# Cross attention's first projections moved into the last self batch, that batch's end moved into the first cross batch, and a fused sum and running minimum for the self scores

## The chip, the cores and the metric

The kernel runs on one core of a Trainium2 chip. The metric is the device time of one execution in microseconds. Three timed executions of the kernel before gave 1744.26, 1123.92 and 1106.73 us, so the median is 1123.92 us. The profiled execution took 1115.16 us.

## The reference, cut to what matters

One decoder layer over 16 batches of 112 tokens of width 256, with 16 heads of 16. Each sublayer takes a layer norm of the stream and adds its result to it.

```python
def self_attn(hs):                        # hs = layernorm(x)
    scores = q @ k.T * SCALE              # 112 x 112 for each of the 16 heads
    esc = eq @ ek.T * SCALE * decay
    attn = softmax(scores + 0.5 * esc)    # subtracts each row's largest score
    mixed = v + 0.3 * a * cos(p) * sup + 0.3 * a * sin(p) * roll(sup, 1)
    res = hs + (attn @ mixed) @ Wo.T + bo
    return layernorm(res) * ln_g + ln_b
def cross_attn(query, ctx):               # ctx: 375 rows of 192 for each batch
    attn = softmax(q @ k.T * SCALE)       # 112 x 375 for each of the 16 heads
    return (attn @ v) @ Wo + bo
x = x + self_attn(layernorm(x))
x = x + cross_attn(layernorm(x), ctx)
x = x + experts(layernorm(x))             # 8 experts, the best 2 of each token
```

Batches do not depend on each other until the experts, where tokens are sorted by expert.

## The kernel before, in words

Five engines run five programs written by hand, each strictly in its written order, and they meet only at semaphores. The order of the work is therefore the order of the code in each engine's block. PE multiplies, DVE (VectorE) and ACT (ScalarE) read PSUM and write SBUF, POOL (GpSimd) works in SBUF alone, SP issues most transfers.

**Self stage.** `self_batch` exists once on PE, ACT and DVE and is run for 16 batches. A batch has four groups of four heads. For a group, `scores` writes two sorts of products into PSUM; `join` on DVE (L1221) turns them into softmax input with three instructions over 112 x 448 elements: a multiplication of the second sort by the decay (L1226), a sum with the first (L1229), and the negated maximum of each head's row (L1232). `exps` on ACT then takes the exponential, head by head, with the maximum as bias; `turn_probs` on PE transposes, `copy_pT` on ACT copies back, `weigh` multiplies by the values. While batch b is in its groups, PE projects batch b+1 (`proj_qe`, `proj_k`, `proj_v`, `proj_vs`, all through PSUM bank 7), and the end of batch b-1 is worked off: `turn_o`, `self_att` (division by the softmax sum), `turn_att`, `proj_o`, `self_res` (residual and statistics), a square root on POOL (`root_res`), and one batch later still `self_norm` on DVE. After the sixteenth batch these ends are worked off one after the other.

**Between the stages.** `statistics(1)` on DVE aggregates the row statistics of all 16 batches, `root(1)` on POOL raises 16 columns to the power -0.5, `xrows` on DVE normalises batch 0, and the projections of the first cross batch follow on PE (L929 keys, L910 transposition, L917 queries, L937 values), with ACT copying the keys.

**Cross stage.** `cross_batch` runs in steps n = 0 to 15, one head each. `xscore` (L950) writes a head's scores, `xmax` on DVE (L1338) takes the maximum, and eight steps later `xagain` (L970) computes the scores once more, transposed and with the maximum subtracted, for the exponential `xexp` on ACT (L644). Queries and keys are used as three bf16 parts each: `split` on POOL (L515, L517, L519) makes the parts, they go to DRAM (`k_spread`, by SP; `q_spread`, by `spread_queries` on ACT) and come back in six pieces each, issued by SP (L367, L372, L375). The first score of a batch waits for the pieces of its queries. During batch b the steps also do batch b+1's projections (keys at n = 0 and 2, queries at n = 3, values at `V_STEPS`), and ACT issues batch b+1's `q_spread` at n = 7, behind a wait for POOL's split. `FIRST`, `SECOND`, `MIDDLE`, `LAST` and `DRAIN` name a batch's place, and select what its steps contain.

## Time and profile before

| | us |
|---|---|
| median of three executions | 1123.92 |
| the two that agree | 1106.73, 1123.92 |
| profiled execution | 1115.16 |
| its span, first to last instruction | 1113.3 |
| self stage (batches 0 to 14), in the span | 61.8 to 286.3 |
| last self batch and the way to the first cross score | 286.3 to 339.1 |
| cross stage | 339.1 to about 703 |
| routing, and the load of the experts' weights | about 703 to 816 |
| experts | 816 to 1113.3 |

In the profile a row of a timeline gives the start, the time, the engine, the line of the code, the operation, and in brackets how long the engine had been idle before it and what ended that. [...]

### The profile page before, as it was taken

The page shows a single profiled execution, that of the slowest core. Times are in us where ns is not written, and L with a number is a line of the kernel's source. Part 1 is how long each engine was busy: PE and PEld are TensorE (multiplying, and loading weights), DVE is VectorE, ACT ScalarE, POOL GpSimd, SP SyncE. Part 2 cuts the span into 40 slices and gives each one's busy share as a digit, 9 for nine tenths or more (in the row PEclk, how much of TensorE's full clock was granted, in tenths as well). Part 3 has the DMA queues.
Part 4 walks back from the last instruction along what each step waited for, and adds up shares of the span by engine and source line. Part 5 has one row for each costly group of instructions (what it writes and reads, how often), then busy time and mean ns, then how long its engine had stood idle before and what let it go on. Part 6 is the DMA issues. An engine that isn't in the chain of part 4 may idle for free.

```text
span 1113.3 us, 22515 instructions
## 1 busy us (share of the span) xinstructions
PE 932.2 (84%) x6858; PEld 668.8 (60%) x6859; DVE 572.6 (51%) x1374; ACT 423.2 (38%) x988; POOL 362.0 (33%) x490
## 2 busy tenths in 40 slices
PE   1789888988747999999999999963059999999996
PEld 1677677777524666666666666663026767676764
DVE  3368888888634366556767567635012222222221
ACT  1735445454402344445555455620012222222221
POOL 3734433433232222223422244031723232322222
PEclk9999999999765588779999799955579999999998
DMA  9600000000015435443566445279434444444442
GB/s 212 182 2 1 1 0 0 0 0 0 0 47 122 90 81 119 93 91 91 112 132 120 91 100 112 52 252 376 146 96 123 104 125 106 124 107 120 111 119 56
DMA packets 84862, 106.17 MB, mean 95 GB/s; under 512 B 28584, under 2 KB 72136, under 8 KB 84808
## 3 DMA queue, kind: packets, MB, share of 16 engines
q1 hardware_dynamic: 65456, 94.75, 32.0%
q0 software_dynamic: 6576, 8.29, 4.7%
q10 hardware_dynamic: 12800, 2.75, 1.1%
q8 instruction: 16, 0.26, 0.1%
q14 instruction: 14, 0.11, 0.0%
HBM read 78.78 MB, written 26.98 MB: 95 GB/s over the span
## 4 chain that ended last, share of the span: by engine, by line
PE 52%; DVE 15%; issue 12%; POOL 10%; ACT 6%; DMA 2%; ACTq 1%; SPq 1%; DVEq 1%; POOLq 1%
PE banks L1089 11%; PE banks L1108 11%; PE banks L937 4%; DVE big L1229 3%; DVE big L1226 3%; PE banks L929 3%; PE banks L970 3%; PE banks L1100 3%; PE banks L950 3%; PE banks L982 3%; POOL big L515 3%; POOL slots L550 3%; POOL big L517 2%; POOL big L519 2%; PE banks L811 2%
## 5 line engine op out<-in xcount | busy, mean ns | idle before, releaser
L1338 DVE TENSOR_REDUCE big<-banks 112x1 f32<-112x375 f32 x256 | 136.5, 543 | 113.8 <-PE banks L950 112.9
L644 ACT ACTIVATE big<-banks 125x336 f32<-125x336 f32 x256 | 111.7, 452 | 108.5 <-PE banks L970 81.4
L1089 PE MATMUL banks<-big,xT 128*128 x280 | 127.5, 599 | 1.1 <-DVE xT L1483 0.6
L1108 PE MATMUL banks<-big,work 128*128 x560 | 126.8, 379 | 0.8 <-ACT work L734 0.8
L1491 DVE TENSOR_TENSOR work<-banks,work 128x512 f32<-128x512 f32 x70 | 45.3, 686 | 143.6 <-DMA work<-in_b 134.4
L515 POOL TENSOR_TENSOR big<-big 128x375 f32<-128x375 f32 (+1 forms) x48 | 38.6, 804 | 246.3 <-ACT big L671 244.0
L729 ACT ACTIVATE work<-work 128x512 f32<-128x512 f32 x70 | 43.0, 630 | 196.6 <-DVE work L1491 196.6
L600 ACT ACTIVATE big<-big 112x112 f32<-112x112 f32 x256 | 78.4, 376 | 98.4 <-DVE big L1232 98.2
L1108 PEld LDWEIGHTS banks<-big,work 128*128 128x128 f32 x560 | 103.7, 190 | 13.7 <-issue 1.1
L950 PE MATMUL banks<-work,big 96*112 96x375 bf16 x256 | 96.1, 376 | 18.1 <-DMA big<-q_spread 10.3
L970 PEld LDWEIGHTS banks<-big,work 108*125 108x125 bf16 x768 | 85.9, 151 | 39.3 <-ACT big L644 16.7
L970 PE MATMUL banks<-big,work 108*125 108x112 bf16 x768 | 95.9, 238 | 11.4 <-ACT big L644 11.3
L776 PE MATMUL banks<-big 128*128 (+1 forms) x640 | 84.1, 285 | 5.7 <-DVE big L1190 4.7
L776 PEld LDWEIGHTS banks<-big 128*128 128x128 f32 x640 | 78.3, 198 | 9.1 <-DVE big L1190 5.4
L982 PE MATMUL banks<-big 125*32 125x112 f32 x1536 | 82.6, 291 | 0.2 <-ACT big L644 0.2
L1089 PEld LDWEIGHTS banks<-big,xT 128*128 128x128 f32 x280 | 51.0, 192 | 52.8 <-issue 52.8
L557 POOL TENSOR_TENSOR ys<-ys,meta 128x256 f32<-128x256 f32 x35 | 21.3, 609 | 188.4 <-DVE ys L1498 188.4
L937 PE MATMUL banks<-big 96*125 96x256 f32 x192 | 65.1, 472 | 1.1 <-ACT big L671 1.1
L464 POOL TENSOR_TENSOR big<-big 128x224 f32<-128x224 f32 x64 | 38.6, 633 | 82.6 <-DVE big L1190 76.1
L562 POOL DMA_INDIRECT out<-ys,meta x35 | 55.1, 1575 | 28.0 <-POOL ys L557 28.0
L950 PEld LDWEIGHTS banks<-work,big 96*112 96x112 bf16 x256 | 36.7, 144 | 44.2 <-DVE big L1338 18.5
L734 ACT COPY work<-banks 128x512 f32<-128x512 f32 x70 | 37.7, 589 | 66.4 <-PE banks L1100 66.4
(164 smaller groups left out, 1554.3 us busy)
## 6 DMA issues: line engine op xcount, KB each, us to landing
work<-in_b SPq DMA_DIRECT2D x35, 640.0 KB, 3.8
work<-k_spread SPq DMA_DIRECT2D x192, 93.8 KB, 3.3
big<-in_w SPq DMA_DIRECT2D x16, 1024.0 KB, 12.9
k_spread<-big SPq DMA_DIRECT2D x32, 281.2 KB, 3.2
big<-q_spread SPq DMA_DIRECT2D x96, 56.0 KB, 3.0
slots<-fill SPq DMA_DIRECT2D x1, 4644.0 KB, 17.4
xt<-slots SPq DMA_DIRECT2D x36, 128.0 KB, 2.0
big<-in_ctxT SPq DMA_DIRECT2D x16, 281.2 KB, 3.5
```

Source lines behind the costliest of these rows:

```text
L515: pool.tensor_tensor(x, x, parts[:, 0], ALU.subtract).then_inc(split_step, 1)
L562: pool.indirect_dma_start(out, bass.IndirectOffsetOnAxis(meta[u][:, 1:2].bitcast(I32), 0), ys[u][:], None, compute_op=ALU.add).then_inc(ad ...
L600: e = act.activation(prob[k][:, a, :], score[k][:, a, :], ACT.Exp, bias=nmax[k][:, a:a + 1])
L644: act.activation(xprobT[n % 8][:], bank[2 + n % 2][0:KBS, 0:KB * S], ACT.Exp, scale=SCALE).then_inc(xexp_done, 1)
L776: m = pe.matmul(where[:, c * S:c * S + S], w[:, kk, c * P:c * P + P], hsT_all[:, kk, bass.ds(b.n * S, S)], start=(kk == 0), stop=(kk == DC ...
L937: m = pe.matmul(v_bank(kb), cT[b.u][:, kk, kb * KBS:kb * KBS + KBS], xw_v[:, kk, :], start=(kk == 0), stop=(kk == 1))
L950: pe.matmul(bank[j][0:S, 0:KV], qst[b.u][0:STACK, n, :], kst[b.u][0:STACK, n, :], start=True, stop=True).then_inc(xs_done, 1)
L970: m = pe.matmul(bank[2 + n % 2][0:KBS, kb * S:kb * S + S], kst[b.u][:, n, kb * KBS:kb * KBS + KBS], qst[b.u][:, n, :], start=True, stop=True)
L982: m = pe.matmul(bank[6][STRIP * j:STRIP * j + STRIP, a * S:a * S + S], xv[b.u][:, kb, a * HPG + j, :], xprobT[(a * HPG + j) % 8][:, kb * S ...
L1089: m = pe.matmul(bank[2 + k][:, :], xT[j.u][:, c, :], w1[:, at(e), c, k * HALF:(k + 1) * HALF].rearrange("p e f -> p (e f)"), start=(c == 0 ...
L1108: m = pe.matmul(bank[6 + j.u][:, 0:D], hidT[j.u][:, f, :], w2[:, at(e), f, :].rearrange("p e d -> p (e d)"), start=(f == 0), stop=(f == FC ...
L1338: dve.tensor_reduce(nmax_x[:, n:n + 1], bank[n % 2][0:S, 0:KV], AX.X, ALU.max, negate=True).then_inc(xmax_done, 1)
```

## The change

Four things change.

1. In `join`, the sum and the maximum are replaced by `tensor_tensor_reduce`, once a head: it writes the negated sum and keeps the minimum of what it writes, which is the negated maximum. `exps` multiplies by -1 again.
2. The last self batch (`last`) does, where another batch would project its successor, the first cross batch's keys, transposition and queries, and at its end the first two thirds of the values. Since the last four batches have no statistics yet, the root is taken for the first 12 (`EARLY`) inside the last self batch, and for the other four in the first cross batch.
3. The end of the last self batch (`turn_o`, `self_att`, `turn_att`, `proj_o`, `self_res`, `self_norm` twice) stands in the steps of the first cross batch. Cross buffers therefore no longer share SBUF with those of the self stage, except `xprobT`.
4. In every cross batch the value projections stand at steps 7, 9 and 13 (8, 10 and 12 before) and are taken at 10, 11 and 15 (12, 14 and 15); the turned maximum has PSUM bank 4 for itself, is turned behind `xagain` and is copied at the beginning of ACT's step.

```diff
-V_STEPS = (8, 10, 12)
+V_STEPS = (7, 9, 13)
+EARLY = B - 4
...
         taken[0] = shared
+        xprobT = [part(KBS, KB * S) for k in range(8)]
+        taken[0] = self_end
...
+        def v_bank(kb, first):
+
+            return bank[7 if first else 5][0:KBS, kb % 2 * D:kb % 2 * D + D]
...
+        def max_bank():
+
+            return bank[4][STACK:FULL, 0:S]
...
+            pool.wait_ge(s_ve, 2)
+            pool.tensor_tensor(rstd[:, 0:EARLY], ve[:, 0:EARLY], neghalf[:, 0:EARLY], ALU.pow).then_inc(s_rstd, 1)
+            split_keys(Batch(0, 0), True)
+            root_res(Batch(B // 2 - 1, 0))
+            split_queries(Batch(0, 0))
+            add_xbo(Batch(0, 0))
+            root_res(Batch(B // 2 - 1, 1))
+            split_batch(Batch(0, 1))
+            pool.wait_ge(s_ve, 3)
+            pool.tensor_tensor(rstd[:, EARLY:B], ve[:, EARLY:B], neghalf[:, EARLY:B], ALU.pow).then_inc(s_rstd, 1)
...
-                    e = act.activation(prob[k][:, a, :], score[k][:, a, :], ACT.Exp, bias=nmax[k][:, a:a + 1])
+                    e = act.activation(prob[k][:, a, :], score[k][:, a, :], ACT.Exp, bias=nmax[k][:, a:a + 1], scale=-1.0)
...
                 exps(b, 1)
+                if last:
+                    xcopy_k(x0, 0, True)
                 copy_pT(b, 0)
                 exps(b, 2)
                 if not first:
                     copy_attT(b.prev())
+                if last:
+                    xcopy_k(x0, 1, True)
                 copy_pT(b, 1)
                 exps(b, 3)
+                if last:
+                    xcopy_hsT(x0, True)
...
                 if not last:
                     proj_qe(b.next(), False)
+                else:
+                    pe.wait_ge(w2_in, N_W2 * 16)
+                    pe.wait_ge(vs_ready[b.u], b.i + 1)
+                    proj_xk(x0, 0, True)
...
                 if not last:
                     proj_v(b.next())
+                else:
+                    pe.wait_ge(xk_ready[0], DC)
+                    turn_xrows(x0, None)
...
                 if not last:
                     proj_vs(b.next())
+                else:
+                    proj_xq(x0)
...
-                    b5, m5 = earlier(b, n, 6, place)
-                    if b5 is not None and m5 % HPG == 0:
-                        turn_max(b5, m5 // HPG, n)
                     if bb is not None:
                         xagain(bb, m)
+                    b6, m6 = earlier(b, n, 6, place)
+                    if b6 is not None and m6 % HPG == 0:
+                        turn_max(b6, m6 // HPG)
...
+                    if place == FIRST:
+                        s15 = Batch(B // 2 - 1, 1)
+                        if n == 0:
+                            pe.wait_ge(oT_ready, B)
+                            proj_xv(b, 2, True)
+                        if n == 1:
+                            turn_o(s15)
+                            pe.wait_ge(xv_ready[0], KB)
+                        if n == 3:
+                            turn_att(s15)
+                        if n == 5:
+                            proj_o(s15)
+                        if n == 12:
+                            pe.wait_ge(res_done, B)
...
-                dve.tensor_tensor(score[k][:].rearrange("s (g a) t -> s g a t", g=2), of_heads(k, 0),
-                                  esc[k][:].rearrange("s (g a) t -> s g a t", g=2), ALU.add).then_inc(s_read[k], 1)
-                dve.wait_ge(s_read[k], n + 1)
-                dve.tensor_reduce(nmax[k][:], score[k][:], AX.X, ALU.max, negate=True).then_inc(max_done[k], 1)
+                for a in range(HPG):
+                    last = dve.tensor_tensor_reduce(score[k][:, a, :], of_heads(k, 0)[:, a // 2, a % 2, :],
+                                                    esc[k][:, a, :], -1.0, 3.0e38, ALU.add, ALU.min, nmax[k][:, a:a + 1])
+                last.then_inc(s_read[k], 1)
...
+            def variances(lo, hi):
+                dve.wait_ge(s_stat, B + hi)
+                for b in range(lo, hi):
+                    dve.bn_aggr(mv[:, b, :], stat[:, b, :]).then_inc(s_mv, 1)
+                dve.wait_ge(s_mv, B + hi)
+                dve.tensor_scalar(ve[:, lo:hi], mv[:, lo:hi, 1], EPS, None, ALU.add).then_inc(s_ve, 1)
...
+                if last:
+                    variances(0, EARLY)
                 join(b, 1)
...
+                    dve.wait_ge(s_rstd, 2)
+                    xrows(x0, True)
                 join(b, 2)
...
+                else:
+                    take_xq(x0, True)
+                if not first:
                     self_res(b.prev())
...
+                    if place == FIRST:
+                        s15 = Batch(B // 2 - 1, 1)
+                        if n == 0:
+                            take_xv(b, 2, True)
+                            self_norm(s15.prev())
+                        if n == 2:
+                            self_att(s15)
+                        if n == 6:
+                            self_res(s15)
+                        if n == 9:
+                            self_norm(s15)
+                        if n == 10:
+                            variances(EARLY, B)
```

In the changed kernel's order, DVE's row of `tensor_tensor_reduce` is a pair: an instruction over 112 x 112 elements and one that writes a single column. This is DVE from the end of the last self batch's first join (the other pairs of a join read the same).

```order
L1274 ISA big<-banks,big 112x112
L1274 ISA big 112x1
L1308 BN_AGGR mv<-stat 112x2 x12
L1310 TENSOR_SCALAR ve<-mv 112x12
L1269 TENSOR_TENSOR big<-banks,big 112x448
...
L1192 TENSOR_SCALAR hs<-X,mv,rstd 112x256
L1269 TENSOR_TENSOR big<-banks,big 112x448
```

Before, a join was one L1226, one L1229 and one L1232; now it is one L1269 and four pairs, nine instructions for three. The 12 aggregations stand between the first two joins, the normalisation of cross batch 0 between the second and the third.

POOL behind its last self batch, before (`root_res` twice, `root(1)`, then the split of batch 0's keys, queries, and the bias):

```order
L488 TENSOR_TENSOR rstd<-ve,neghalf 112x1 x2
L427 TENSOR_TENSOR rstd<-ve,neghalf 112x16
L515 TENSOR_TENSOR big<-big 128x375
L517 TENSOR_TENSOR big<-big,ones 128x375
L519 TENSOR_TENSOR big<-big 128x375
...
L515 TENSOR_TENSOR big<-big 128x224
...
L530 TENSOR_TENSOR X<-X,big 112x256
L515 TENSOR_TENSOR big<-big 128x375
```

and the same place in the changed kernel:

```order
L543 TENSOR_TENSOR rstd<-ve,neghalf 112x12
L516 TENSOR_TENSOR big<-big 128x375
...
L495 TENSOR_TENSOR rstd<-ve,neghalf 112x1
L516 TENSOR_TENSOR big<-big 128x224
...
L535 TENSOR_TENSOR X<-X,big 112x256
L495 TENSOR_TENSOR rstd<-ve,neghalf 112x1
L516 TENSOR_TENSOR big<-big 128x375
```

The root of self batch 14 now stands between batch 0's keys and its queries, and the root of self batch 15 stands ahead of the whole split of cross batch 1.

PE in the first steps of the first cross batch, now (L974 scores, L961 values, L951 keys of batch 1, L864 `turn_o`, L932 transposition of batch 1, L870 `turn_att`, L939 queries of batch 1, L877 `proj_o`):

```order
L974 MATMUL banks<-work,big 112x375
L961 MATMUL banks<-big 125x256 x2
L951 MATMUL banks<-big 128x375 x2
...
L864 MATMUL banks<-ident,big 112x128 x4
L932 MATMUL banks<-ident,hs 128x112 x2
...
L870 MATMUL banks<-ident,big 128x112 x2
L939 MATMUL banks<-hsT,big 128x112 x4
L974 MATMUL banks<-work,big 112x375 x2
L877 MATMUL banks<-big 112x256 x2
```

Before, only the scores, the keys, the transposition and the queries of batch 1 stood there; the last third of batch 0's values and the three pieces of self batch 15's end came in.

## Rows read from the trace of the kernel before

**Rows 1.** Busy time by window; columns as told above, then transfers and GB/s.
```profile
61.80:286.30 224.50, 200.92 (x2022) 159.74 (x2022) 189.53 (x377) 112.17 (x327) 85.62 (x149) 1.00 0.00 0
286.30:339.10 52.80, 27.84 (x139) 16.98 (x138) 19.43 (x59) 11.42 (x30) 14.77 (x19) 0.60 0.16 41
339.10:363.50 24.40, 22.86 (x98) 14.71 (x98) 13.43 (x34) 7.39 (x16) 7.60 (x10) 0.57 0.56 117
363.50:399.70 36.20, 35.97 (x208) 23.21 (x205) 15.12 (x44) 12.40 (x27) 7.62 (x10) 0.50 0.33 74
399.70:703.00 303.30, 285.95 (x2649) 194.84 (x2647) 203.24 (x541) 152.98 (x351) 98.71 (x130) 0.92 0.50 107
```
**Rows 2.** Timeline of DVE in a steady self batch.
```profile
241.88 0.62 DVE L1226 TENSOR_TENSOR big<-banks,big 112x448 f32<-112x448 f32 x1 [1.31 <-PE banks L811]
242.54 0.62 DVE L1229 TENSOR_TENSOR big<-banks,big 112x448 f32<-112x448 f32 x1
243.20 0.62 DVE L1232 TENSOR_REDUCE big<-big 112x4 f32<-112x448 f32 x1
243.73 0.61 DVE L1226 TENSOR_TENSOR big<-banks,big 112x448 f32<-112x448 f32 x1
```
**Rows 3.** DVE's groups by line; name, count, busy us, mean ns.
```profile
L1259 DVE TENSOR_SCALAR ve<-mv 112x1 f32<-112x1 f32 x16 | 2.5, 154 | 0.6
L1443 DVE TENSOR_TENSOR many<-banks,counts 112x112 f32<-112x112 f32 x1 | 0.3, 274 | 3.9 <-PE banks L1069 3.9
```
**Rows 4.** Timeline of DVE and POOL across the boundary.
```profile
287.39 0.62 DVE L1226 TENSOR_TENSOR big<-banks,big 112x448 f32<-112x448 f32 x1 [1.40 <-PE banks L811]
...
314.28 1.17 DVE L1143 BATCH_NORM_AGGREGATE mv<-stat 112x2 f32<-112x6 f32 x16
...
311.80 0.55 POOL L488 TENSOR_TENSOR rstd<-ve,neghalf 112x1 f32<-112x1 f32 x1 [9.30 <-DVE ve L1259]
315.82 2.91 POOL L427 TENSOR_TENSOR rstd<-ve,neghalf 112x16 f32<-112x16 f32 x1 [3.48 <-DVE ve L1145]
...
328.63 0.61 POOL L515 TENSOR_TENSOR big<-big 128x224 f32<-128x224 f32 x1
...
329.96 0.61 POOL L519 TENSOR_TENSOR big<-big 128x224 bf16<-128x224 f32 x1
```
**Rows 5.** Timeline of PE across the boundary and the first cross batch.
```profile
300.20 0.95 PE L823 MATMUL banks<-ident,big 112*112 112x112 f32 x4
...
308.20 2.05 PE L854 MATMUL banks<-big 128*112 128x256 f32 x4 [0.43 <-ACT big L619]
310.81 2.84 PE L929 MATMUL banks<-big 96*128 96x375 f32 x4 [0.56 <-issue]
...
320.46 2.05 PE L917 MATMUL banks<-hsT,big 128*128 128x112 f32 x8 [0.59 <-ACT hsT L662]
339.12 0.56 PE L950 MATMUL banks<-work,big 96*112 96x375 bf16 x1 [10.34 <-DMA big<-q_spread]
...
353.89 0.57 PE L970 MATMUL banks<-big,work 108*125 108x112 bf16 x3
...
363.46 0.56 PE L950 MATMUL banks<-work,big 96*112 96x375 bf16 x1
```
**Rows 6.** Timeline of POOL in the first cross batch, its split for batch 1.
```profile
347.33 0.92 POOL L515 TENSOR_TENSOR big<-big 128x375 f32<-128x375 f32 x1 [1.27 <-ACT big L671]
...
351.36 0.64 POOL L519 TENSOR_TENSOR big<-big 128x224 bf16<-128x224 f32 x1
```
**Rows 7.** Timeline of PE: the first scores of cross batches 2 and 3.
```profile
399.70 0.32 PE L950 MATMUL banks<-work,big 96*112 96x375 bf16 x1
...
421.23 0.32 PE L950 MATMUL banks<-work,big 96*112 96x375 bf16 x1
```
**Rows 8.** Busy time by window: the cross stage's clock after a stall.
```profile
431.60:435.00 3.40, 1.58 (x14) 1.03 (x16) 2.22 (x6) 0.79 (x2) 1.32 (x2) 1.00 0.81 202
...
438.40:441.80 3.40, 3.40 (x20) 2.40 (x18) 1.69 (x7) 1.40 (x3) 0.00 (x0) 0.50 0.62 159
```

More of the change, by code:

```diff
@@ L189, in decoder @@
         mparts = part16(S, NHG, 3, HPG)
-        xprobT = [part(KBS, KB * S) for k in range(8)]
         w_gate = sb("w_gate", [P, DC, E])
@@ L501, in _ @@
                     root_res(Batch(i - 1, u))
-            for u in range(2):
-                root_res(Batch(B // 2 - 1, u))
-            pool.wait_ge(res_done, B)
-            pool.wait_ge(ln_rstd, B)
-            root(1)
             def like(x):
@@ L621, in self_batch @@
             def self_batch(b, first, last):
+                x0 = Batch(0, 0)
                 exps(b, 0)
@@ L686, in cross_batch @@
                 for n in range(H):
+                    b6, m6 = earlier(b, n, 6, place)
+                    if b6 is not None and m6 % HPG == 0:
+                        xcopy_max(b6, m6 // HPG)
+                    if place == FIRST and n == 4:
+                        copy_attT(Batch(B // 2 - 1, 1))
                     if place < LAST:
@@ L887, in self_batch @@
                     weigh(b, 3)
-                    turn_o(b)
-                    turn_att(b)
-                    proj_o(b)
-            pe.wait_ge(w1_in, N_W1 * 16)
-            for u in range(2):
-                pe.wait_ge(hsT_kept[u], B // 2)
-                pe.wait_ge(lg_done[u], B // 2)
-            pe.wait_ge(z_ready, 1)
-            b0 = Batch(0, 0)
-            proj_qe(b0, True)
-            proj_k(b0)
-            proj_v(b0)
-            proj_vs(b0)
-            over_batches(pe, self_batch)
+                    pe.wait_ge(xq_ready[0], 2)
+                    proj_xv(x0, 0, True)
+                    proj_xv(x0, 1, True)
             def turn_xrows(b, prev_done):
@@ L1018, in cross_batch @@
                         wait_xagain(bb, m, FIRST if place == FIRST else MIDDLE)
-                    b5, m5 = earlier(b, n, 6, place)
-                    if b5 is not None and m5 % HPG == 0:
-                        turn_max(b5, m5 // HPG, n)
                     if bb is not None:
                         xagain(bb, m)
+                    b6, m6 = earlier(b, n, 6, place)
+                    if b6 is not None and m6 % HPG == 0:
+                        turn_max(b6, m6 // HPG)
                     for kb in range(KB):
@@ L1046, in cross_batch @@
                             proj_xo(b.prev())
-            pe.wait_ge(w2_in, N_W2 * 16)
-            pe.wait_ge(res_done, B)
-            proj_xk(b0, 0, True)
-            turn_xrows(b0, None)
-            proj_xq(b0)
-            proj_xk(b0, 1, True)
-            for kb in range(KB):
-                proj_xv(b0, kb)
+            pe.wait_ge(w1_in, N_W1 * 16)
+            for u in range(2):
+                pe.wait_ge(hsT_kept[u], B // 2)
+                pe.wait_ge(lg_done[u], B // 2)
+            pe.wait_ge(z_ready, 1)
+            b0 = Batch(0, 0)
+            proj_qe(b0, True)
+            proj_k(b0)
+            proj_v(b0)
+            proj_vs(b0)
+            over_batches(pe, self_batch)
+            for k in range(2):
+                pe.wait_ge(s_read[k], 2 * B)
             over_batches_and_drain(pe, cross_batch)
@@ L1379, in cross_batch @@
                         if n == 0:
+                            if place == SECOND:
+                                dve.wait_ge(s_rstd, 3)
                             xrows(nb, False)
```

120 lines of the change are left out of this document (63 added, 57 removed).

## The prediction

> **What bounds the kernel now.** I read the table by window first [rows 1]. The self stage has DVE busy for 189.5 of 224.5 us and PE for 200.9, at the full clock. The boundary from 286.3 to 339.1 has PE busy for 27.8 of 52.8 us, at a mean clock of 0.60. The first two cross batches run at 0.57 and 0.50, the rest of the stage at 0.92 with PE busy for 94% of it. Routing and the experts are not touched by the change.
>
> Then the timelines. In a steady self batch DVE waits once, 1.31 us for the first scores, and from there works without a gap [rows 2]; the next batch's first scores come after the fourth join's exponentials and transpositions. So DVE's four joins lie on the path of every batch. At the boundary DVE, POOL, PE and two rounds of transfers follow one another: the last aggregation at 314.28, the 16-column root of 2.91 us at 315.82, the queries on PE at 320.46, the split of the queries done at 330.57 (329.96 + 0.61), the first cross score at 339.12 [rows 4, 5]. The transfers after the split thus take 8.55 us.
>
> **The fused sum and minimum.** 64 joins (16 batches of 4). A join starts at 241.88 and the next instruction after it at 243.73; sum and maximum together take DVE from 242.54 to 243.73, 1.19 us [rows 2]. In their place stand four pairs of an instruction over 112 x 112 and one that writes one column. No row shows either, so I bound the pair.
> - From below: an instruction over 112 elements with a PSUM source takes 0.274 us [rows 3], and one that nothing waits for gives the engine up before it is over: L1232 runs until 243.82, the next starts at 243.73, 0.09 earlier [rows 2]. That makes 0.18. A small one in a queue without waits costs 0.073 (16 aggregations in 1.17 us [rows 4]). A pair is 0.26, four are 1.03: 0.16 less than now.
> - From above: the column is written only when the first has run to its end: 0.274 + 0.154 [rows 3] = 0.43, four are 1.71: 0.52 more than now.
>
> I take 0.27, near the lower end, since the row nearest to a pair that waits for no semaphore is the queue of aggregations: 1.08, 0.11 less a join. All of it is on the path, apart from a little that PE holds back when its key projection ends later than DVE: 64 x 0.11 = 7.0 us, and I count **-6**. The ends are 64 x 0.16 = **-10** and 64 x 0.52 = **+33**. The exponentials with a scale, and the extra semaphore wait ahead of the pairs, count as nothing: ACT is busy for half of the stage [rows 1], and the wait is over before the one on the decay product behind it.
>
> [...]
>
> **The boundary, up to the first cross score.** Let J be 287.39, the start of the last self batch's first join [rows 4]. Removed from the path: 16 aggregations and the root, the wait for self batch 15's whole end, both key projections ahead of the queries. What now sets the start is the split of the queries on POOL.
> - DVE gets 12 aggregations with their sum (0.88 + 0.15), then waits for the root of 12 columns. Between 0.55 us for one column and 2.91 for 16 [rows 4] a line gives 2.3; the second join covers 1.85 of it, so 0.5 is waited. With the normalisation (0.4, as DVE takes for a row of that size) the batch's later joins shift by 1.9, say 2.0.
> - Before, the third transposition of probabilities ended at 301.15, J + 13.8 [rows 5]. The queries now follow it: J + 15.8, plus 2.05 for the queries at the half clock [rows 5] is 17.9. DVE takes them (0.7, its time for this piece), and because POOL has the root of self batch 14 ahead of the split, it must also finish that batch's residual statistics (1.4): J + 20.0. Root 0.55, split 1.94 (328.63 to 330.57) [rows 4]: **J + 22.5**.
> - At the full clock throughout, each PE piece is about half as long, and I get J + 20. If on the other side the two key projections (2.84 each [rows 5]) hold up the transpositions with ACT's copies behind them, half of their time shows: J + 25.
>
> The split was done at J + 43.2. It comes 20.7 us earlier, between 18.2 and 23.2, and the first score with it, as the 8.55 us of transfers stay: keys go out before the queries and SP is free.
>
> **The first cross batch.** Now it holds self batch 15's end, and one queue turns this into a wait: POOL has that batch's root ahead of the split for cross batch 1. Let S be the first score. Before, that split ended at 352.00, S + 12.9 [rows 6], and batch 1's first score came at S + 24.3 (363.46) [rows 5]. Now POOL waits for the residual statistics, and these for PE's step 5: two key chunks (5.7), queries (2.05), six scores (3.0), `proj_o` (2.05) [rows 5] and some 3.2 for the transposition, `turn_o`, `turn_att` and the values make 16.0 at the half clock, S + 16.4 with the first take-over. Statistics 1.4, root 0.55, then the split: one key chunk and the queries took 4.67 (347.33 to 352.00 [rows 6]), of which a key chunk is 2.73, and there are two: 7.4, S + 25.8; at the full clock about S + 23.
>
> Queued behind it: ACT stands at its step 7, issuing the queries' transfer, and with it every exponential; PE stops at the third `xagain`. Two prices for batch 1's first score: by the transfers 8.55 after the split (31.5 to 34.3); by PE, which needed 9.6 us from the third `xagain` (353.89) to the next batch [rows 5], that 1.9 after the split as before and the half clock after a stall: 34.5 to 37.3. I take S + 34: the batch is **9.7 us longer**, between 7.2 and 13.
>
> Together the boundary gives -20.7 + 9.7 = **-11**, between -16 (both kind) and -5 (both unkind).
>
> **The later cross batches.** Value projections and the turned maximum move by a step or two; PE has the same instructions, and the stall in the middle of each batch (PE busy for 1.58 of 3.40 us [rows 8]) is ACT waiting at step 7 for POOL's split, which keeps its place: 0. What can move is the clock after these stalls: behind this one it fell to 0.50 [rows 8]. A full-clock batch takes 21.5 us [rows 7]. The mean clock of 0.92 over 303.3 us [rows 1] is 49 us at half, some four dips of 12 us that cost half of it each, at most 6. Another alignment can have one or two more or fewer: ±8, taken as 0. The second cross batch ran its 36.2 us at 0.50 [rows 1], and I take it as unchanged.
>
> **Sum.** 1115.16 (the profiled execution) - 6 - 11 = 1098. The profiled execution lies 8.8 us below the median of 1123.92 and between the two executions that agree.
>
> **Rivals.**
> - *The one-column instruction waits for its pair* (slower). Place: all 64 joins. For it: nine instructions for three. Against it: the overlap in rows 2. Price +33, with the boundary's -11: 1115 + 22 = 1137. The whole change is a loss from 0.34 us a pair on (64 x (1.36 - 1.19) = 11). Chance 0.15.
> - *The first cross batch gives everything back.* ACT held at step 7 and a whole batch at the half clock: 18.2 gained, 13 and more lost, which leaves -3; with -6 it is 1106. For it: POOL's order. Chance 0.17.
> - *The clock comes back in the second cross batch.* Its rows differ from a full-clock batch only in the clock: 36.2 us against 21.5 [rows 1, 7]. If the denser first batch brings the full clock, 14 us more are gained: 1084. For it: the mean of 0.92 later in the stage [rows 1] shows that the clock does come back under this work. Against it: after the new stall PE is where it was before. Chance 0.13.
>
>   [...]
>
> The forecast as told has 0.55.
>
> **Numbers.** The forecast's own range is 1115 - 10 - 16 - 6 = 1083 to 1115 - 2 - 5 + 7 = 1115. Below it lies the clock rival, above it the slow pair; the range of 8 in 10 is 1080 to 1130, which leaves out the upper half of the slow pair's cases and the lower tail of the clock's. A measurement of this kernel tells some 2% from no change. Faster by more than that means below about 1097 (between what the median and the profiled execution would ask): half of the forecast's cases and nearly all of the clock's, 0.42. Slower means above about 1140: the upper part of the slow pair, 0.11. Within: 0.47.
>
> **What would show it.** Right: pairs of 0.25 to 0.30 us in the joins, and a self batch some 0.4 us shorter than now (224.5 / 15 = 15.0); first cross score 20 us closer to the last self batch's first join; in the first cross batch ACT idle for 8 us or more ahead of its second queries' transfer, with POOL's split late behind a root; a first cross batch of 32 to 37 us. Wrong: pairs above 0.34; POOL's split for batch 1 done by S + 15; a second cross batch far below 36 us, or a changed count of half-clock dips after 400 us.

## The result, and the profile after

The changed kernel takes 1077.51 us (median of 10 executions, 1071.09 to 1078.05); the kernel before, run beside it, took 1117.88 us (10 executions, 1105.84 to 1123.92 apart from one of 1744.26). The ratio is **0.966, with a 95% interval of 0.961 to 0.970**: faster by 3.4%, and 20 us below the forecast of 1098. Ratios here leave out executions over 1.5% above the fastest of their kernel, the profiled ones of a_oldsteps, old_pad and old_V7 among them; medians hold them all. The profiled execution took 1075.54 us with a span of 1073.7, where before had 1113.3.

The first lines of the page of after: busy time of PE, its busy tenths in 40 slices of the span, and the granted clock in tenths.

```profile
PE 892.0 (83%) x6858; PEld 653.2 (61%) x6859; DVE 549.5 (51%) x1759; ACT 418.9 (39%) x988; POOL 361.7 (34%) x491
...
PE   1789999999866998889989898670099999999996
...
PEclk9999999999866899999999999755589999999998
```

PE executes as many instructions as before in 40 us less busy time (892.0 against 932.2). Between the dip at the boundary (8668) and routing (7555) the clock now reads 9 throughout; before, it read 887799997999 behind its dip (7655). Busy time by window answers [rows 1]; the stretches are the self stage from first join to last, the boundary, the first two cross batches, and the rest up to the end of PE's cross work. Here as in [rows 1] a row gives the window and its length, then for PE, the weight loads, DVE, ACT and POOL the busy time in it with the number of instructions, then the mean granted TensorE clock as a share of the full one (0.50 is the half clock), the busy share of the DMA engines, and GB/s.

```profile
65.36:281.29 215.93, 201.51 (x2026) 160.83 (x2029) 168.34 (x737) 114.04 (x329) 85.42 (x149) 1.00 0.00 0
281.29:311.77 30.48, 18.84 (x108) 11.88 (x109) 12.94 (x64) 10.07 (x28) 12.57 (x17) 0.69 0.28 70
311.77:343.66 31.89, 22.91 (x111) 15.29 (x111) 20.68 (x54) 7.58 (x17) 9.25 (x12) 0.66 0.35 80
343.66:371.20 27.54, 26.09 (x208) 17.96 (x205) 14.95 (x45) 11.68 (x28) 7.60 (x10) 0.74 0.44 105
371.20:663.40 292.20, 260.76 (x2653) 185.72 (x2652) 200.89 (x548) 150.34 (x351) 98.26 (x130) 0.99 0.54 112
```

The second batch's mean clock is 0.74 where it was 0.50, the rest's 0.99 where it was 0.92. Laid out from mark to mark, the 39.6 us of span (17 were forecast) come from here:

| stretch | before | after | difference | forecast |
|---|---|---|---|---|
| start to the first join | 62.97 | 65.36 | +2.4 | 0 |
| first join to the last self batch's first join | 224.4 | 215.9 | -8.5 | -6 |
| from there to the first cross score | 51.7 | 30.5 | -21.3 | -20.7 |
| first cross batch | 24.3 | 31.9 | +7.6 | +9.7 |
| second cross batch | 36.2 | 27.5 | **-8.7** | 0 |
| the next twelve, up to batch 14's first score | 282.4 | 269.9 | **-12.5** | 0 |
| what is left | 431.2 | 432.6 | +1.4 | 0 |

The first row is scatter: in the runs below the first join starts between 63.0 and 67.8. The two bold rows, -21.2 us, are nearly the whole miss of 22.6.

A join on DVE in after (timeline: start, duration, then line, operation and operands), which answers [rows 2]:

```profile
252.24 0.62 DVE L1269 TENSOR_TENSOR big<-banks,big 112x448 f32<-112x448 f32 x1 [1.39 <-PE banks L834]
253.01 0.27 DVE L1274 CUSTOM_DVE_ANT_0 big<-banks,big 112x112 f32<-112x112 f32 x1
253.21 0.08 DVE L1274 DVE_READ_ACCUMULATOR2_ANT big<- 112x1 f32 x1
253.21 0.27 DVE L1274 CUSTOM_DVE_ANT_0 big<-banks,big 112x112 f32<-112x112 f32 x1
...
253.79 0.62 DVE L1269 TENSOR_TENSOR big<-banks,big 112x448 f32<-112x448 f32 x1
```

A pair goes by in 0.195 us (four from 253.01 to 253.79): the one-column instruction starts at the instant at which the next wide one does, and costs nothing of its own. The join takes 1.55 us instead of 1.85. Neither of the two is held in this trace until the one ahead of it has ended: a wide one runs 0.27 us, its read and the next wide one start 0.20 after it.

POOL at the boundary (timeline of after):

```profile
302.33 0.56 POOL L495 TENSOR_TENSOR rstd<-ve,neghalf 112x1 f32<-112x1 f32 x1 [4.78 <-DVE ve L1303]
...
304.18 0.61 POOL L520 TENSOR_TENSOR big<-big 128x224 bf16<-128x224 f32 x1
...
326.04 0.55 POOL L495 TENSOR_TENSOR rstd<-ve,neghalf 112x1 f32<-112x1 f32 x1 [20.57 <-DVE ve L1303]
...
333.50 0.61 POOL L520 TENSOR_TENSOR big<-big 128x224 bf16<-128x224 f32 x1
```

ACT in the same stretch:

```profile
334.13 0.92 ACTq L680 DMA_DIRECT2D q_spread<-big  x2
335.15 0.79 ACT L668 ACTIVATE big<-banks 125x336 f32<-125x336 f32 x2 [10.68 <-issue]
```

The first split is done at 304.79, 23.5 us after J = 281.29; the split for batch 1 stands behind the root at 326.04, which waited 20.57 us for self batch 15's statistics. ACT then has 10.68 us without work, and PE 6.19 (timeline of PE in after):

```profile
311.77 0.53 PE L974 MATMUL banks<-work,big 96*112 96x375 bf16 x1 [7.78 <-DMA big<-q_spread]
...
335.65 0.56 PE L994 MATMUL banks<-big,work 108*125 108x112 bf16 x3 [6.19 <-ACT big L668]
...
343.66 0.56 PE L974 MATMUL banks<-work,big 96*112 96x375 bf16 x1
```

### The profile page after: what moved, and what is told of

Its sections match the earlier page's. It is cut to its first block, busy times and chain, and to the rows that moved or that the text cites. A ratio compares the mean times of both kernels' runs of the same rounds, so it can differ in the third digit from the quotient of the medians.

```text
span 1073.7 us, 22945 instructions
## 1 busy us (share of the span) xinstructions
PE 892.0 (83%) x6858; PEld 653.2 (61%) x6859; DVE 549.5 (51%) x1759; ACT 418.9 (39%) x988; POOL 361.7 (34%) x491
## 3 DMA queue, kind: packets, MB, share of 16 engines
q1 hardware_dynamic: 65456, 94.75, 33.3%
## 4 chain that ended last, share of the span: by engine, by line
PE 54%; issue 13%; POOL 12%; DVE 9%; ACT 7%; ACTq 2%; DMA 1%; DVEq 1%; POOLq 1%; SPq 0%
PE banks L1132 12%; PE banks L1151 11%; PE banks L799 4%; POOL big L516 3%; POOL big L518 3%; PE banks L961 3%; PE banks L1143 3%; PE banks L834 3%; POOL slots L568 3%; ACT big L618 2%; PE banks L951 2%; POOL big L520 2%; PE banks L846 2%; PE banks L1006 2%; DVE big L1274 2%
## 5 line engine op out<-in xcount | busy, mean ns | idle before, releaser
L1151 PEld LDWEIGHTS banks<-big,work 128*128 128x128 f32 x560 | 103.7, 190 | 13.7 <-issue 1.1
L974 PE MATMUL banks<-work,big 96*112 96x375 bf16 x256 | 89.8, 351 | 22.3 <-DVE big L1388 13.3
L994 PE MATMUL banks<-big,work 108*125 108x112 bf16 x768 | 88.2, 225 | 21.0 <-ACT big L668 21.0
L799 PE MATMUL banks<-big 128*128 (+1 forms) x640 | 86.4, 289 | 5.1 <-DVE big L1233 4.2
L799 PEld LDWEIGHTS banks<-big 128*128 128x128 f32 x640 | 80.5, 203 | 8.8 <-DVE big L1233 4.7
L575 POOL TENSOR_TENSOR ys<-ys,meta 128x256 f32<-128x256 f32 x35 | 21.3, 608 | 189.8 <-DVE ys L1572 189.8
L1006 PE MATMUL banks<-big 125*32 125x112 f32 x1536 | 78.4, 275 | 0.3 <-ACT big L668 0.2
L674 ACT CAST big<-banks 12x448 bf16<-12x448 f32 x64 | 33.5, 524 | 73.1 <-PE banks L981 72.7
L974 PEld LDWEIGHTS banks<-work,big 96*112 96x112 bf16 x256 | 34.3, 134 | 45.0 <-DVE big L1388 24.4
```

The source lines that it names most:

```text
L799: m = pe.matmul(where[:, c * S:c * S + S], w[:, kk, c * P:c * P + P], hsT_all[:, kk, bass.ds(b.n * S, S)], start=(kk == 0), stop=(kk == DC ...
L974: pe.matmul(bank[j][0:S, 0:KV], qst[b.u][0:STACK, n, :], kst[b.u][0:STACK, n, :], start=True, stop=True).then_inc(xs_done, 1)
L994: m = pe.matmul(bank[2 + n % 2][0:KBS, kb * S:kb * S + S], kst[b.u][:, n, kb * KBS:kb * KBS + KBS], qst[b.u][:, n, :], start=True, stop=True)
L1006: m = pe.matmul(bank[6][STRIP * j:STRIP * j + STRIP, a * S:a * S + S], xv[b.u][:, kb, a * HPG + j, :], xprobT[(a * HPG + j) % 8][:, kb * S ...
L1151: m = pe.matmul(bank[6 + j.u][:, 0:D], hidT[j.u][:, f, :], w2[:, at(e), f, :].rearrange("p e d -> p (e d)"), start=(f == 0), stop=(f == FC ...
```

## The experiments

Words used below: the **wait** is PE's in the middle of a cross batch, for ACT's exponential behind the issue of the queries' transfer (`n == 7`), which ACT holds back until POOL's split is done; a **fall** is a stretch at the half clock (0.50). The last column counts the falls between batch 2's first score and batch 14's and gives their lengths. Each kernel has one profiled execution, so a count of falls is a sample of one; the ratios rest on several executions.

| kernel | ratio to before | 95% | first two cross batches | next twelve | falls in these, us |
|---|---|---|---|---|---|
| before | 1 | | 24.3, 36.2 | 282.4 | 4: 7, 13, 14, 13 |
| after | 0.966 | 0.961-0.970 | 31.9, 27.5 | 269.9 | 2: 4, 4 |
| b_join | 1.003 | 0.998-1.007 | 24.1, 27.1 | 296.5 | 7: 7 to 14 |
| b_steps | 0.986 | 0.975-0.997 | 23.4, 27.1 | 269.5 | 1: 4 |
| a_oldjoin | 0.976 | 0.969-0.983 | 33.3, 33.9 | 266.6 | 0 |
| a_oldsteps | 0.992 | 0.986-0.998 | 33.7, 36.4 | 289.8 | 6: 7 to 14 |
| a_oldmax | 0.990 | 0.980-0.999 | 33.0, 27.9 | 280.8 | 2: 10, 3 |
| a_V8 | 0.981 | 0.970-0.991 | 33.8, 27.5 | 286.4 | 5: 10 to 14 |
| a_take9 | 0.990 | 0.984-0.995 | 31.3, 29.6 | 288.9 | 8: 3 to 7 |
| a_pad | 0.979 | 0.971-0.988 | 33.6, 27.5 | 275.3 | 2: 3, 3 |
| old_pad | 0.983 | 0.973-0.993 | 34.4, 27.6 | 287.5 | 4: 10 to 14 |
| old_V79 | 0.972 | 0.962-0.981 | 32.1, 35.9 | 270.8 | 3: 7, 7, 7 |
| old_V7 | 1.000 | 0.994-1.005 | 33.8, 36.4 | 295.7 | 6: 13 to 14 |
| old_V9 | 0.973 | 0.967-0.979 | 33.1, 26.7 | 269.0 | 1: 14 |
| a_spread6 | 1.020 | 1.011-1.028 | 31.2, 27.8 | 327.9 | 12: 13 to 14 |
| a_spread8 | 0.956 | 0.948-0.964 | 31.9, 27.1 | 254.7 | 1: 3 |
| old_spread8 | 0.964 | 0.956-0.972 | 33.7, 36.4 | 254.2 | 0 |
| b_spread8 | 0.976 | 0.967-0.985 | 23.1, 26.3 | 254.9 | 0 |
| a_pool | 0.965 | 0.956-0.974 | 27.3, 27.5 | 266.9 | 0 |
| a_both | **0.948** | 0.941-0.955 | 27.3, 26.9 | 258.5 | 4: 3, 4, 3, 3 |

### Which part of the change saved the time

**The join alone** (b_join): before with the four pairs (the edit is shown in part; the exponentials' sign and a wait ahead of the pairs belong to it).

```diff
-                dve.tensor_tensor(score[k]..., ALU.add).then_inc(s_read[k], 1)
-                dve.wait_ge(s_read[k], n + 1)
-                dve.tensor_reduce(nmax[k][:], score[k][:], AX.X, ALU.max, negate=True)...
+                for a in range(HPG):
+                    last = dve.tensor_tensor_reduce(score[k][:, a, :], ..., -1.0, 3.0e38, ALU.add, ALU.min, nmax[k][:, a:a + 1])
```

> The kernel before with the fused join alone (part 1 of the change). Theory steps (the moved value projections, take-overs and turned maximum of part 4 keep the clock up in the later cross batches) and theory start (the state in which the cross stage begins decides how often the clock falls later) agree on the self stage: 15 batches shorter by 0.66 us each, 10 us, so 1106 to 1110 where the kernel before has 1118; the half-clock stretches after the boundary stay as they are before, some 95 us in all. If instead the self stage's end time alone shifts the clock's stretches, their number changes by one or two, 6 us each.

Measured: 1116.61 us, no difference. The self stage is shorter as expected (first join to last, 215.1 us against 224.4), but there are seven falls where before has four, more than either theory expected. A gain of 9 us, and as much in the second cross batch, was given back later by the clock: 14 us in the twelve batches and 6 behind them.

**Part 4 alone** (b_steps): before with the moved steps, banks and turned maximum.

```diff
-V_STEPS = (8, 10, 12)
+V_STEPS = (7, 9, 13)
...
-                        if n in (12, 14, 15):
+                        if n in (10, 11, 15):
...
-            return bank[2 + step % 2][STACK:FULL, KB * S:KB * S + S]
+            return bank[4][STACK:FULL, 0:S]
```

> The kernel before with part 4 alone: value projections at steps 7, 9, 13, all of them in bank 5, the turned maximum in bank 4 behind the second scores. Theory steps: the half-clock stretches of the later batches (21 us lost in before) all but vanish, each full-clock batch takes 22.2 instead of 21.7 us, so about 14 us faster: 1104; the second cross batch may stay at half clock. Theory start: only the 0.5 us a batch show, 1118 + 7 = 1125, with the stretches as before.

Measured: 1097.04 us; one fall, and twelve batches in 269.5 us. The part that the prediction had put at nothing is worth more than the join.

**The join undone** (a_oldjoin): after with the old three instructions.

> The changed kernel with the old three-instruction join (part 1 undone). Both theories: the self batches go back to 15.2 us, 15 x 0.66 = 10 us, so 1077 + 10 = 1087; the cross stage as in the changed kernel, with two short half-clock stretches after 360 us. If the join's time showed only in part, because PE's key projection ends later than DVE, 1081 to 1084.

Measured: 1084.89 us, 7.4 more than after by the medians; first join to last takes 226.1 us against 215.9. With the clock kept up, the join's gain stays.

**Part 4 undone** (a_oldsteps): after with the old steps, banks and turned maximum in the steady batches.

> The changed kernel with part 4 undone: value projections at steps 8, 10, 12, the third in bank 4, the turned maximum in banks 2 and 3 ahead of the second scores. Theory steps: the full-clock batch goes back to 21.7 us (13 x 0.5 = 7 us less), but half-clock stretches of some 13 us come back in four or so batches, 6 us each, so 1077 - 7 + 21 = 1091. Theory start: the stretches stay away, 1077 - 7 = 1070.

Measured: 1110.37 us; six falls, and the second batch wholly at the half clock (36.4 us). Three quarters of the change's gain go with this part (0.8% is left of 3.4%). Theory start is not settled by this run, as its second batch is not that of after; it falls with b_join and b_steps, whose first two batches are alike (24.1 and 27.1 us, 23.4 and 27.1), with seven falls in the one and a short one in the other. The granted clock in tenths, from its page:

```profile
PEclk9979999999865579977898998855579999999998
```

**Half of part 4 undone** (a_oldmax): only the turned maximum goes back to banks 2 and 3, ahead of the second scores.

> The changed kernel with half of part 4 undone: the turned maximum again in banks 2 and 3 and ahead of the second scores; value projections stay at steps 7, 9, 13 in bank 5. Theory values (the value projections' places, with PE's short waits of 0.52 and 0.36 us behind the middle of the batch, keep the clock up): 1077, between 1073 and 1081. Theory maximum (the turned maximum's place does it): like the kernel with all of part 4 undone, 1095 to 1112.

Measured: 1093.74 us, between the two. Two falls, one of them longer than after's, so the maximum's place has little to do with the clock, as far as one execution tells; but a batch at the full clock takes 22.9 us instead of 22.3, 7 us over twelve.

### Is the wait the cause of the falls?

**The issue one step later** (a_spread8 on after, old_spread8 on a_oldsteps, b_spread8 on before):

```diff
-                        if n == 7:
+                        if n == 8:
                             spread_queries(b.next())
```

> The changed kernel with ACT's issue of the queries' transfer at step 8 instead of 7, one exponential later. The split it waits for is done about then, so PE's wait of 1.07 us in the middle of each batch should mostly go. If that wait is on the path: 13 batches shorter by 0.5 to 1 us, and no half-clock stretches at all: 1077 - 7 to -13, 1064 to 1070. Rival (the transfers behind it then end later than the last scores of the batch, and PE waits at the next batch's first score instead): 1077 or a few us more.

> The changed kernel with part 4 undone and ACT's issue of the queries' transfer at step 8. Theory stall (the clock falls after the wait of about 1 us in the middle of the batch, which both orders have, and the old order makes the fall longer): without the wait the half-clock stretches go, 1110 - 33 - 10 = 1067 or so. Theory density (the old order leaves PE no short waits, and a denser PE loses its clock): the stretches stay or become more, 1105 or above.

> The kernel before with ACT's issue of the queries' transfer at step 8, and nothing of the change. Theory stall: the half-clock stretches after the second cross batch go (21 us in the profiled execution of before), and 13 batches lose 0.7 us of waits each, 9 us: 1118 - 30 = 1088. Theory start (the boundary's long waits bring on what follows): falls remain, 1105 to 1110.

Measured: 1059.88, 1069.32 and 1082.09 us. The wait is gone and the falls with it, but for a short one, in the old order as in the new: twelve batches take 254.7, 254.2 and 254.9 us. The granted clock of old_spread8, to be held against that of a_oldsteps above:

```profile
PEclk9979999999966589999999999855599999999998
```

With no wait, part 4 is worth nothing in these batches. The density theory fell: in old_spread8 and b_spread8 PE is busy for 97% and 96% of these batches, more than in a_oldsteps (95%), and the clock never falls. On the kernel before, this one number brings 2.4% without anything of the change.

**The issue one step earlier** (a_spread6: `n == 6`).

> The changed kernel with ACT's issue of the queries' transfer at step 6, so that the same wait for POOL's split holds up one exponential more and PE's wait in the middle of the batch grows from 1.07 us to 2 or 2.5. Theory stall (this wait is what costs the clock): falls come back although part 4 is in place, in half of the batches or more, so 13 x 1.2 + 6 x 4 = 40 us at most, 1095 to 1117. Theory waits (what keeps the clock up in the changed kernel are the short waits 5 and 6 us later): only the wait's own length shows, 1077 + 10 to 16 = 1087 to 1093, falls as rare as now.

Measured: 1134.48 us. Timeline of PE in one batch of it:

```profile
519.29 0.32 PE L974 MATMUL banks<-work,big 96*112 96x375 bf16 x1
521.02 0.42 PE L994 MATMUL banks<-big,work 108*125 108x112 bf16 x3 [1.40 <-ACT big L668]
521.24 0.52 PE L974 MATMUL banks<-work,big 96*112 96x375 bf16 x1
...
522.53 2.07 PE L961 MATMUL banks<-big 96*125 96x256 f32 x4
```

Its granted clock in tenths, from the page:

```profile
PEclk9999999999767777777777777775569999999998
```

The wait is 1.40 us instead of 1.07, less than expected, and every one of the twelve batches has a fall of 13 or 14 us: the score behind the wait already takes 0.52 us where the one ahead took 0.32. The run costs 57 us, but it changes two things: the wait is a third of a microsecond longer, and as it stands one step earlier, the next value projection (L961) starts 1.51 us behind its end instead of 0.64 (next section). Which of the two does it stays open; length alone does not, as single waits of 1.52 us (after), 1.58 (old_V79) and 1.64 (old_V7) had no fall right behind them.

The edits to step 8 and to step 6 move the queries' transfer together with the wait. That the wait and not the transfer is the cause rests on where the falls begin: in a_spread6 0.2 to 0.3 us behind the wait's end, in before, b_join, a_oldsteps, old_V7, old_V79, old_V9, old_pad and a_V8 1.2 to 2.5 us behind it, 35 of 36 times; the one other (in before) comes 1.8 us behind a wait of 1.00 us for DVE, three steps earlier.

### Why the same wait costs less in the changed order

After has its wait of 1.03 to 1.07 us in every batch (once 1.52) and hardly falls; a_oldsteps has 1.03 us and falls in six of twelve.

**Short waits or places** (a_take9: `take_xv` at steps 9, 10, 15; old_V79: a_oldsteps with `V_STEPS = (7, 9, 13)`; a_V8: after with `V_STEPS = (8, 10, 13)`).

> The changed kernel with DVE's first two take-overs of value projections one step earlier (steps 9 and 10 instead of 10 and 11). PE's order is the same. Theory waits (PE's short waits of 0.52 and 0.36 us behind the middle of the batch keep the clock up): these waits change place or go, the batch gets up to 0.5 us shorter and falls come back, 1085 to 1105. Theory places (where the value projections stand in PE's order): falls stay rare, 1070 to 1078.

> The changed kernel with part 4 undone but for the value projections' places in PE's order (steps 7, 9, 13; old banks, old take-overs, old turned maximum). Theory places: falls as rare as with the whole of part 4, and a batch of 21.7 us: 1070 to 1078. Theory waits (these steps alone bring none): falls as with part 4 undone, 1100 to 1112.

> The changed kernel with the first two value projections at the old steps 8 and 10; banks, take-overs and the turned maximum as changed. Theory places: falls come back, 1090 to 1110. Theory waits: DVE still takes these values at steps 10 and 11, so PE's short waits stay or grow, and falls stay rare: 1074 to 1085.

Measured: 1098.93, 1078.49 and 1090.17 us. The short waits of 0.52 and 0.36 us, which part 4 itself brings at step 13, do not keep the clock: old_V79 has none of them and mostly keeps it (three falls of 7 us), and a_V8 has them and falls. The run a_take9 by its time would speak for them, but there they did not go; one grew into a second wait of 1.00 to 1.07 us, 4 us behind the first, and the eight falls begin 0.7 to 1.5 us behind that one.

**The batch's length** (old_pad, a_pad): the first matmul of the third value projection is made twice, which leaves the result as it is.

```diff
+                if kb == 2 and not first:
+                    pe.matmul(v_bank(kb, first), cT[b.u][:, 0, ...], xw_v[:, 0, :], start=True, stop=True)
```

> The changed kernel with part 4 undone and one matmul of the third value projection made twice in each batch, which makes the batch about 0.5 us longer, near the 22.2 us that it takes with part 4, by denser work and without a wait. Theory length (the batch's length decides whether the wait in its middle meets the clock's regulation at a bad moment): falls as rare as in the changed kernel, 1110 - 25 = 1085. Theory waits (part 4 works through its short waits of 0.52 and 0.36 us): falls as with part 4 undone, 1110 + 7 = 1117, at least 1100.

> The changed kernel with one matmul of the third value projection made twice in each batch. Theory length (a batch of 22.2 us is a lucky one): the batch is 0.5 us longer and falls come back, 1090 or above. Theories waits and places: falls stay rare, 13 x 0.4 to 0.5 = 6 us longer, 1083.

Measured: 1108.87 and 1084.19 us. A batch of 22.7 us in the new order keeps the clock but for two short falls, so 22.2 is not a lucky length. One of 22.1 us in the old order fell four times in the profiled execution; but old_pad's executions reach from 1086 to 1124 us, and the two fastest (1086.43, 1092.37) lie near a_pad, so this half is weaker.

**Which of the two places** (old_V7: a_oldsteps with `(7, 10, 13)`; old_V9: with `(8, 9, 13)`).

> The changed kernel with part 4 undone, but the first value projection at step 7 and the third at 13; the second stays at step 10. Theory ahead (a projection right ahead of the wait is what makes it cost the clock): falls as rare as with both moved, 1072 to 1083. Theory behind (the projection directly behind the wait brings the clock back soon): falls as with part 4 undone, 1100 to 1112.

> The changed kernel with part 4 undone, but the second value projection at step 9, directly behind the wait, and the third at 13; the first stays at step 8. Theory ahead: falls as with part 4 undone, 1100 to 1112. Theory behind: falls rare or short, 1072 to 1083.

Measured: 1117.01 and 1079.81 us. Timeline of PE around the wait in old_V7:

```profile
539.23 0.38 PE L994 MATMUL banks<-big,work 108*125 108x112 bf16 x3 [1.06 <-ACT big L668]
539.54 0.40 PE L1006 MATMUL banks<-big 125*32 125x112 f32 x8
539.87 0.37 PE L974 MATMUL banks<-work,big 96*112 96x375 bf16 x1
...
540.95 1.98 PE L961 MATMUL banks<-big 96*125 96x256 f32 x4
```

And in old_V9:

```profile
524.44 0.38 PE L994 MATMUL banks<-big,work 108*125 108x112 bf16 x3 [1.07 <-ACT big L668]
524.75 0.40 PE L1006 MATMUL banks<-big 125*32 125x112 f32 x8
525.08 1.13 PE L961 MATMUL banks<-big 96*125 96x256 f32 x4
```

In old_V9 the four f32 matmuls of a value projection (L961) start 0.64 us behind the wait's end, in old_V7 1.72 us behind it, where they already take 1.98 us instead of 1.13. Old_V9's one fall follows a wait of 1.82 us. So it is the second value projection directly behind the wait that keeps the clock, with the first at step 7 (old_V79) or 8 (old_V9). The other kernels with this wait bear it out. In the nine that have the projection there (after, b_steps, a_oldjoin, a_oldmax, a_take9, a_pad, a_pool, old_V79, old_V9), 4 of 108 batches have a fall within 2.5 us of the wait's end; in the six that have it a step later (before, b_join, a_oldsteps, a_V8, old_pad, old_V7), 31 of 72 (15 of 36 in before, b_join and a_V8 alone). Why one batch of such a kernel falls and the next, with the same wait, does not, stays open. Why a projection at that place helps is not shown.

The short falls that are left in the changed order have another wait ahead of them. Timeline of PE at the second one in after, with the middle wait for comparison:

```profile
563.29 0.38 PE L994 MATMUL banks<-big,work 108*125 108x112 bf16 x3 [1.07 <-ACT big L668]
...
564.89 0.32 PE L974 MATMUL banks<-work,big 96*112 96x375 bf16 x1
...
567.58 0.37 PE L974 MATMUL banks<-work,big 96*112 96x375 bf16 x1 [0.59 <-DVE big L1388]
...
568.80 1.46 PE L961 MATMUL banks<-big 96*125 96x256 f32 x4 [0.36 <-DVE big L1383]
...
570.92 0.52 PE L974 MATMUL banks<-work,big 96*112 96x375 bf16 x1
```

The score behind the middle wait still takes 0.32 us; the half clock begins 6.2 us behind that wait's end, 0.66 us behind the second of PE's two waits for DVE at step 13. All twelve falls of after, a_both, a_oldmax, a_pad, a_spread8 and b_steps begin 0.1 to 0.7 us behind this pair of waits. No run takes the pair away from the changed order, so it is not shown that the pair is their cause.

### What more could be had

**POOL's order** (a_pool): the splits go ahead of the roots that nothing there needs yet.

```diff
             split_keys(Batch(0, 0), True)
-            root_res(Batch(B // 2 - 1, 0))
             split_queries(Batch(0, 0))
+            root_res(Batch(B // 2 - 1, 0))
             add_xbo(Batch(0, 0))
-            root_res(Batch(B // 2 - 1, 1))
             split_batch(Batch(0, 1))
+            root_res(Batch(B // 2 - 1, 1))
```

> The changed kernel with POOL's order at the boundary altered: the queries' split of cross batch 0 ahead of the root of self batch 14, and the splits of cross batch 1 ahead of the root of self batch 15. Theory queue (the 10.7 us in which ACT stands ahead of its second transfer of queries, and PE's 6.2 us behind it, come from POOL's wait for that root alone): first cross score 1.9 us earlier, cross batch 1's first score about 24 us after it instead of 31.9, so 1077 - 9.5 = 1068, and up to 5 us less if the clock then stays up in batch 1. Rival (PE at the half clock with self batch 15's end sets the first cross batch anyway): 2 us at most, 1075.

Measured: 1067.33 us, 10.2 us under after by the medians. The ratios do not tell the two apart (0.965 and 0.966), as before ran at 1107.82 beside this one and at 1117.88 beside after; so the gain is read from the trace. The first score comes 1.2 us earlier, the first batch takes 27.3 us, and the next twelve take 3.0 us less. ACT in that batch, to be held against its 10.68 us above:

```profile
326.27 0.92 ACTq L680 DMA_DIRECT2D q_spread<-big  x2
327.28 0.79 ACT L668 ACTIVATE big<-banks 125x336 f32<-125x336 f32 x2 [2.96 <-PE banks L994]
```

**Both remedies** (a_both: a_pool and the issue at step 8).

> The changed kernel with both remedies together: POOL's splits ahead of the two roots at the boundary, and ACT's issue of the queries' transfer at step 8. Alone they gave 10.2 us (1077.5 to 1067.3) and 17.6 us (to 1059.9). They act in different batches, so if they add: 1050. If the first cross batch's wait at step 7 is what the later issue already shortens, less: 1055 to 1059.

Measured: 1053.78 us, the fastest here: 2.2% under after by the medians, 1.8% by the ratios; a little less than the sum, as four short falls came (258.5 us for the twelve batches, 254.7 in a_spread8).

## Why the prediction was wrong, step by step

- **The fused join**: right in kind, too small. The pair was put at 0.27 us, with 0.26 as the least; it is 0.195, because the one-column instruction overlaps the next wide one wholly where 0.073 us were charged for it. DVE saves 0.30 us a join instead of 0.11, but of the 1.2 us a batch only 0.66 come out (15.19 to 14.53 in the steady batches), since DVE now waits for PE (15 waits ahead of L1233, 6.5 us in all; ahead of L1190, the same operation in before, one of 0.3). The term is -8.5 to -10 (a_oldjoin less after is 10.2), at the end of the range that was given, not -6; where the clock falls once in the first self batch, as in nine other kernels with the pairs, 4 to 7 us are left of it against before (217.5 to 220.2 us for the stretch). The rival of the waiting one-column instruction fell.
- **The boundary**: right. Split at J + 23.5 (22.5), first score 21.3 us earlier (20.7), though with some luck: the split came 1.0 us later than told, and the transfers behind it took 7.0 us and not the same 8.55.
- **The first cross batch**: the mechanism as told, POOL's root ahead of the split, with ACT idle for 10.68 us and the batch at 31.9 us. It lost 7.6 us and not 9.7, as the root started at S + 14.3, 3.5 us before its estimate. Together the boundary gave -13.7 where -11 stood, inside its -16 to -5.
- **The later cross batches: the step that failed.** "Value projections and the turned maximum move by a step or two; PE has the same instructions ...: 0", with ±8 for the clock; of the second batch it says "I take it as unchanged". The same matmuls in another place decided whether the wait in the middle of the batch cost the clock. Twelve batches gave 12.5 us, outside the ±8: some 19 less lost to falls (282.4 is 22 over twelve batches of 21.7, 269.9 is 3 over twelve of 22.25), and 6.6 given back because the full-clock batch got longer. The second batch gave 8.7 more (next point). The prediction had seen the dips, their cost and the wait ahead of them, and took their number for chance. The time does vary from one execution to the next (before over 18 us), but what stands behind the wait sets how often the dips come (in 4 of 108 batches with the second value projection directly behind it, in 31 of 72 with it a step later). Two of the prediction's own signs of being wrong, a second batch far below 36 us and a changed count of dips, came.
- **The second cross batch** left the half clock, as the third rival said (27.5 us against 36.2). A denser first batch is neither needed nor enough for it: with the first batch as it was, b_join, b_steps and b_spread8 show 26.3 to 27.1 us too, and a_oldsteps, old_V7, old_V79 and old_spread8, with the changed one, 35.9 to 36.4. What decides it stays open; its second value projection sits at the old or the new step in kernels of both kinds. So 8.7 us of the miss have no shown cause.
- The forecast and this rival were taken as alternatives. They add: 1115.2 + 2.4 - 8.5 - 13.7 - 8.7 = 1086.7, and the later batches with what is left, -12.5 + 1.4, make it 1075.6, where the profiled execution took 1075.54.

## What to carry to other kernels

Where the matrix engine's clock falls in some batches of a loop and not in others, look for the wait ahead of each fall and treat it as the cost, not its 1 us: here moving one DMA issue by one step took the wait away and saved 18 us, and moving it one step the other way cost 57. If such a wait can't go, try the step's longest run of matmuls directly behind it: here that was the second value projection (1.13 us in old_V9), and 4 of 108 batches fell against 31 of 72. An edit that moves no work off an engine can still be worth more than one that does (here 0.986 in b_steps against 1.003 in b_join), so a part that only reorders needs a price with bounds as wide as the clock's.

## What the runs showed of the hardware that was not expected

- A wait of 1.40 us in every batch, with the next long matmuls 1.51 us behind its end, brought the half clock for 13 to 14 us in 12 of 12 batches (a_spread6). Waits of mostly 1.0 to 1.1 us brought it in 31 of 72 batches where the second value projection came a step later, and in 4 of 108 where it came directly behind them.
- Pairs of shorter waits, 0.52 to 0.61 us and 0.28 to 0.57, stood ahead of falls of 3 or 4 us, once of 10 (a_oldmax), in 12 of the 72 batches of after, a_both, a_oldmax, a_pad, a_spread8 and b_steps. Single waits of 0.75 to 0.99 us in five batches of b_spread8 brought none.
- On DVE, an operation with an accumulator output over 112 x 112 has a pitch of 0.195 us, and its 0.08 us accumulator read starts with the next one and adds nothing.
